# Three of four images through the experts as rows sorted by expert, in blocks of 128 rows

## What was changed

The tokens of images 0 to 2 (768, two experts each, 1536 rows) are written by indirect DMA to a DRAM buffer `rows_in`, sorted by expert: each expert has room for 768 rows there, and the buffer of 6144 rows of 1 KB is cleared first. A token's place is its rank within its expert, computed with matmuls against a triangular matrix. From the counts a table of 19 blocks of 128 rows is made (first row, expert). A block is loaded, transposed, split into high and low, multiplied with its expert's `w_in`, passed through gelu, transposed and split again, multiplied with `w_out`, and written to `rows_out`. The weights' address is a register that TensorE's queue loads from the table. In the end 12 indirect DMAs fetch the rows of 128 tokens each and VectorE adds them with their weights. Image 3 stays dense. The blocks come behind the attention of all images, because they need the routing of image 2. Some other work moves as well: the third pieces and two splits from VectorE to GpSimd, other PSUM banks, two V tiles instead of one, and 112 spin matmuls stay 112.

```diff
+R = B - 1
+CAP = R * N
+NB = (2 * CAP - E) // P + E
+ROWS = E * CAP
+XB = 4
+YG = 4
+CLEARS = 4
...
+            def clear_rows(i):
+                sp.wait_ge(s_zero, 1)
+                of = rows_in.rearrange("(n p a) d -> p n (a d)", p=P, a=NT)[:, ROWS // N // CLEARS * i:ROWS // N // CLEARS * (i + 1), :]
...
+                sp.dma_start(of, zeros).then_inc(d_zero, 16)
+            def block_in(j):
+                if j < XB:
+                    sp.wait_ge(s_tab, 1)
+                    sp.wait_ge(d_scat, 16 * R * NT * 2)
+                    sp.wait_ge(s_ST, H * R)
+                if j >= XB:
+                    sp.wait_ge(s_xbT, j - XB + 1)
+                row = sp.value_load(tab[0:1, 0, j:j + 1], min_val=0, max_val=ROWS - P)
+                sp.dma_start(xg[j % XB][:], rows_in[bass.ds(row, P), :]).then_inc(d_xg[j % XB], 16)
+            def block_out(j):
+                sp.wait_ge(s_y, j + 1)
+                sp.dma_start(rows_out[j * P:(j + 1) * P, :], yb[j % 2][:]).then_inc(d_y[j % 2], 16)
...
+            def send_rows(b):
...
+                for n in range(NT * 2):
+                    pool.indirect_dma_start(rows_in, bass.IndirectOffsetOnAxis(ap=pos[:, b, n:n + 1], axis=0),
+                                            x2[:, n // 2, :], None).then_inc(d_scat, 16)
+            def fetch_row(n):
+                b, of = n // (NT * 2), n % (NT * 2)
+                if n < YG:
+                    for i in range(2):
+                        pool.wait_ge(d_y[i], 16 * ((NB + 1 - i) // 2))
...
+                if n >= YG:
+                    pool.wait_ge(s_comb, n - YG + 1)
+                pool.indirect_dma_start(yg[n % YG][:], None, rows_out,
+                                        bass.IndirectOffsetOnAxis(ap=pos_out[:, b, of:of + 1], axis=0)).then_inc(d_yg[n % YG], 16)
...
+            def block_high(j):
+                act.wait_ge(s_xbT, j + 1)
...
+                act.activation(xb_hi[j % 2][:], ps_xb[:, 0:N].rearrange("p (c n) -> p c n", c=NC), ACT.Copy).then_inc(s_xbhi, 1)
+            def block_gelu(j):
+                act.wait_ge(s_bl1, j + 1)
...
+                act.activation(hg[j % 2][:], ps_bh[:, 0:N], ACT.Gelu_apprx_tanh).then_inc(s_bg, 1)
...
+            def block_low(j):
+                dve.wait_ge(s_xbhi, j + 1)
+                dve.tensor_tensor(xb_lo[j % 2][:], ps_xb[:, 0:N].rearrange("p (c n) -> p c n", c=NC),
+                                  xb_hi[j % 2][:].bitcast(F32), ALU.subtract).then_inc(s_xblo, 1)
...
+            def block_transposes(j):
+                pe.wait_ge(d_xg[j % XB], 16 * (j // XB + 1))
...
+                    pe.wait_ge(s_xblo, j)
+                for c in range(NC):
+                    mm = pe.transpose(ps_xb[:, c * P:(c + 1) * P], xg[j % XB][:, c * P:(c + 1) * P], ident)
+                mm.then_inc(s_xbT, 1)
+            def block_layer1(j):
+                pe.wait_ge(s_xblo, j + 1)
...
+                    pe.wait_ge(s_bg, j)
+                at_expert[0] = pe.value_load(tab[0:1, 1, j:j + 1], min_val=0, max_val=(E - 1) * D)
+                o = ps_bh[:, 0:D]
+                pe.matmul(o, ones_r[:], bias[:, bass.ds(at_expert[0], D)], start=True, stop=False)
+                for c in range(NC):
+                    w = wi_hi_flat[:, bass.ds(at_expert[0] + c * E * D, D)]
+                    pe.matmul(o, xb_hi[j % 2][:, c, :], w, start=False, stop=False)
+                    pe.matmul(o, xb_lo[j % 2][:, c, :], w, start=False, stop=False)
+                for c in range(NC):
+                    w = wi_lo_flat[:, bass.ds(at_expert[0] + c * E * D, D)]
+                    mm = pe.matmul(o, xb_hi[j % 2][:, c, :], w, start=False, stop=(c == NC - 1))
+                mm.then_inc(s_bl1, 1)
...
+            def block_layer2(j):
+                pe.wait_ge(s_hblo, j + 1)
...
+                    pe.wait_ge(s_y, j)
+                at_expert[1] = pe.value_load(tab[0:1, 1, j:j + 1], min_val=0, max_val=(E - 1) * D)
+                o = ps_y[:, 0:D]
...
+            block_transposes(4)
+            block_layer2(1)
+            block_layer1(4)
+            block_transposes(5)
+            hidden_transposes(3)
+            block_layer2(2)
+            block_transposes(6)
+            block_layer1(5)
...
+            layer2(3, 0)
+            block_layer2(16)
+            hidden_transposes(17)
+            block_layer1(18)
+            block_layer2(17)
+            hidden_transposes(18)
+            block_layer2(18)
             layer2(3, 1)
+            layer1(3, 4)
             layer2(3, 2)
             layer2(3, 3)
+            for e in range(5, 8):
+                layer1(3, e)
+            for e in range(4, 8):
                 layer2(3, e)
```

More of the change, by code:

```diff
@@ L82, in build @@
         warm = sb("warm", [P, 1])
-        wt = sb("wt", [KF, NF, D])
+        dense = ExitStack()
+        g = [dense.enter_context(nc.sbuf_tensor(f"g{i}", [P, NC, N], F32)) for i in range(2)]
+        dense.close()
         qk = sb("qk", [P, 4, N])
@@ L362, in _ @@
-            store(2)
+            stack(3, 0, 0)
+            stack(3, 1, 0)
+            stack(3, 0, 1)
+            load_b_in()
+            stack(3, 1, 1)
+            stack(3, 1, 2)
+            stack(3, 0, 2)
+            max_rows(2, 1)
+            max_rows(3, 0)
+            max_rows(3, 1)
+            block_in(0)
+            block_in(1)
+            bias_rows()
+            block_in(2)
+            block_in(4)
+            block_in(5)
+            block_in(3)
+            block_out(0)
@@ new lines, in _ @@
+            block_in(7)
+            block_in(6)
+            block_out(1)
+            for e in range(8, 11):
+                block_in(e)
+            for e in range(2, 6):
+                block_out(e)
+            block_in(11)
+            block_in(12)
+            block_in(14)
+            block_out(6)
+            block_in(13)
+            block_out(7)
+            block_out(8)
+            block_in(16)
+            block_in(15)
+            block_out(9)
+            block_out(10)
+            block_in(17)
@@ L363, in _ @@
+            block_out(11)
+            block_in(18)
+            block_out(13)
+            block_out(12)
+            for e in range(14, 19):
+                block_out(e)
+            for e in range(3):
+                store(e)
             store_last(0)
@@ L463, in _ @@
             norm_factors(0)
             norm_factors(1)
+            residual_factors(0)
+            residual_factors(1)
+            residual_scale(0)
+            third_piece(1, 0)
             wi_low(0)
-            residual_factors(0)
-            for e in range(1, 5):
-                wi_low(e)
+            wi_low(1)
+            third_piece(1, 1)
+            residual_bias(0)
+            b_out_low()
+            norm_factors(2)
+            zeros()
+            residual_scale(1)
+            zn_low(2)
@@ L504, in _ @@
[L504 to L521, removed]
@@ L522, in _ @@
-            g_low(2, 6)
+            wi_low(3)
+            third_piece(2, 0)
+            wo_low(4)
+            wi_low(4)
+            wi_low(5)
+            residual_factors(3)
+            norm_factors(3)
+            rsqrt(0)
+            zn_low(3)
+            wo_low(5)
+            gate_low(0)
+            third_piece(3, 0)
+            wi_low(6)
+            third_piece(3, 1)
+            send_rows(0)
+            rsqrt(1)
+            wo_low(6)
+            wo_low(7)
+            residual_scale(2)
@@ L523, in _ @@
+            residual_bias(2)
+            gate_low(1)
+            b_in_low()
+            send_rows(1)
+            rsqrt(2)
+            residual_scale(3)
+            gate_low(2)
+            send_rows(2)
+            residual_bias(3)
+            wi_low(7)
             rsqrt(3)
-            g_low(2, 7)
-            for e in range(7):
+            gate_low(3)
+            for e in range(4):
                 g_low(3, e)
+            fetch_row(0)
+            fetch_row(1)
+            g_low(3, 4)
@@ L528, in _ @@
+            for e in range(2, 5):
+                fetch_row(e)
+            g_low(3, 5)
+            for e in range(5, 8):
+                fetch_row(e)
+            g_low(3, 6)
+            for e in range(8, 12):
+                fetch_row(e)
         @block.scalar
@@ new lines, in order_matrix, with gate_high @@
+            def order_matrix():
+                act.wait_ge(d_route, 16)
+                act.activation(lower_b[:], lower, ACT.Copy)
+                act.activation(tri_b[:], tri, ACT.Copy).then_inc(s_tri, 1)
+            def gate_high(b):
+                act.wait_ge(s_gate, b + 1)
+                if b >= 1:
+                    act.wait_ge(s_gTp, b)
+                for i in (2, 0):
+                    last = act.activation(gate3[:, :, i * E:(i + 1) * E], gate[b % 2][:], ACT.Copy)
+                last.then_inc(s_g3, 1)
@@ L700, in _ @@
-            for h in range(4, 14):
+            exp(0, 4)
+            exp(0, 5)
+            order_matrix()
+            for h in range(6, 11):
                 exp(0, h)
```

(329 more changed lines are left out.)

1204 lines of the change are left out of this document (631 added, 573 removed).

## The program it belongs to

```python
logits = x2 @ router_w
probs = jax.nn.softmax(logits, axis=-1)
top_p, top_e = jax.lax.top_k(probs, K)          # K = 2 of E = 8
...
for e in range(E):
    m = (se == e)[:, None]
    h = h + jnp.where(m, jax.nn.gelu(xd @ w_in[e] + b_in[e]), 0.0)
for e in range(E):
    m = (se == e)[:, None]
    y = y + jnp.where(m, h @ w_out[e] + b_out[e], 0.0)
out = jnp.zeros((T, Dm), x.dtype).at[st].add(y * sp[:, None])
...
h = _L0_tok_ref(x, L0_tok_W, L0_tok_gamma)
h = h + _L0_attn_ref(_layernorm(h, axis=-1), ...)
h = h + _L0_ffn_ref(_layernorm(h, axis=-1), ...)
```

## The kernel as it stood

| | |
|---|---|
| time, median of 2 runs | 232.31 us (231.77 to 232.84) |
| the profiled execution: own time, span | 233.3 us, 231.8 us |
| PEld (weight loads) busy | 179.8 us, 78% |
| ScalarE (ACT) busy | 141.3 us, 61% |
| GpSimd (POOL) busy | 104.7 us, 45% |
| DMA moved | 15.19 MB, mean 66 GB/s |
| mean granted TensorE clock | 0.993 |

### Its profile

How to read it: one execution, slowest core, us unless ns; L and a number is a source line. 1 busy time by engine, 2 the same in 40 slices (tenths; PEclk the granted TensorE clock), 3 DMA queues, 4 the chain that set the end, 5 groups by cost and what they waited for, 6 DMA issues and landing times. The chain is left out here.

```text
span 231.8 us, 4769 instructions
## 1 busy us (share of the span) xinstructions
PE 215.1 (93%) x1784; PEld 179.8 (78%) x1784; DVE 144.8 (62%) x388; ACT 141.3 (61%) x272; POOL 104.7 (45%) x98
## 2 busy tenths in 40 slices
PE   7988668799899999999899999999999999899994
PEld 6868556455577899999688677989986389799994
DVE  1389759986866657678975615688864035633535
ACT  2225690488777955335628869845669795389651
POOL 8522460079711379894455300751430918234350
PEclk9999979999999999999999999999999999999999
DMA  6995943201000036200000004600010000010001
GB/s 167 382 419 231 241 118 92 71 2 46 20 2 3 4 88 170 76 1 0 0 5 1 3 2 132 188 1 3 0 47 6 0 3 0 0 48 0 3 0 47
DMA packets 10030, 15.19 MB, mean 66 GB/s; under 512 B 1056, under 2 KB 8552, under 8 KB 9752
## 3 DMA queue, kind: packets, MB, share of 16 engines
q1 hardware_dynamic: 8712, 13.28, 18.4%
q10 hardware_dynamic: 1296, 1.61, 2.5%
HBM read 7.45 MB, written 1.05 MB: 37 GB/s over the span
## 5 line engine op out<-in xcount | busy, mean ns | idle before, releaser
L428 POOL TENSOR_TENSOR g_lo<-stage_o,g_hi 128x512 fp32r<-128x512 f32 x31 | 39.9, 1291 | 63.7 <-ACT g_hi L662 56.9
L927 DVE TENSOR_REDUCE neg_max<-bank 128x2 f32<-128x512 f32 x64 | 42.0, 686 | 11.1 <-PE bank L1318 10.7
L616 ACT ACTIVATE probs<-bank 128x512 f32<-128x512 f32 x64 | 35.2, 593 | 9.0 <-PE bank L1350 8.6
L1244 PE MATMUL bank<-x2T_hi,wi_hi 128*128 128x256 f32 x128 | 37.7, 294 | 0.0
L957 DVE SCALAR_TENSOR_TENSOR stage_o<-bank,gate,stage_o 128x256 f32<-128x256 f32 x50 | 21.9, 479 | 23.9 <-PE bank L1480 23.1
L1244 PE MATMUL bank<-x2T_hi,wi_lo 128*128 128x256 f32 x128 | 36.0, 282 | 0.0
L1244 PE MATMUL bank<-x2T_lo,wi_hi 128*128 128x256 f32 x128 | 35.8, 280 | 0.0
L656 ACT ACTIVATE stage_o<-bank,cols 128x256 f32<-128x256 f32 x64 | 26.7, 470 | 6.8 <-PE bank L1244 6.7
L662 ACT ACTIVATE g_hi<-stage_o 128x512 fp32r<-128x512 f32 x32 | 20.2, 632 | 14.6 <-PE bank L1480 13.8
L1474 PE MATMUL bank<-wo_hi,g_hi 128*128 128x256 f32 x128 | 27.2, 294 | 0.7 <-DVE stage_o L957 0.5
L1318 PE MATMUL bank<-k_st,q_st 96*128 96x256 bf16 x128 | 24.2, 283 | 3.9 <-DMA k_st<-piece 1.9
(11 more groups left out here) (131 smaller groups left out, 423.4 us busy)
## 6 DMA issues: line engine op xcount, KB each, us to landing
q_st<-piece SPq DMA_DIRECT2D x24, 128.0 KB, 2.4
k_st<-piece SPq DMA_DIRECT2D x18, 128.0 KB, 2.7
wo_raw<-w_out_dram SPq DMA_DIRECT2D x1, 2048.0 KB, 13.1
wi_raw<-w_in_dram SPq DMA_DIRECT2D x1, 2048.0 KB, 18.8
xs<-xT_dram SPq DMA_DIRECT2D x4, 336.0 KB, 4.5
k_st<-piece ACTq DMA_DIRECT2D x6, 128.0 KB, 2.6
out_dram<-stage_o SPq DMA_DIRECT2D x3, 256.0 KB, 2.2
wa_raw<-w_attn_dram SPq DMA_DIRECT2D x1, 520.0 KB, 9.1
```

Source lines behind the costliest of these rows:

```text
L428: pool.tensor_tensor(g_lo[e % 2][:], g[e % 2][:], g_hi[e % 2][:].bitcast(F32), ALU.subtract).then_inc(s_glo, 1)
L616: act.activation(probs[:, h % (2 * G), :, :], both(ps_t[h % 2]), ACT.Exp, scale=SCALE).then_inc(s_exp, 1)
L927: dve.tensor_reduce(neg_max[:, :, h], both(ps_s[h % 2]), AX, ALU.max, negate=True).then_inc(s_max, 1)
L1244: mm = pe.matmul(o, w, x, start=(i == 0), stop=(i == len(pairs) - 1))
```

## Expected

TensorE was taken to bound the kernel before. Attention ending at 140 us, then image 3's projection and router 5, blocks 42, image 3's experts 23, waits 4 and end 3 gave 217 us, range 202 to 240.

## Timing with the edit

Slower: a run takes 18.2% more time than it did.

The changed kernel takes 274.98 us (median of 2 runs, 274.96 to 275.00) against 232.31 us: a ratio of 1.182, 95% interval 1.177 to 1.186. It is 42.7 us slower.

What follows compares the result with a forecast made beforehand.

Steps and rivals of the forecast that it cites:

- TensorE bounds the kernel before: Whole old kernel: TensorE, busy 215.1 of 231.8 us, sets the time; a net 26 us of its work leaves.
- 57 us of experts leave the attention stage, which could then end near 130 us, and near 140 for VectorE's sake: Attention stage: 480 matmuls, 57 us, go; TensorE alone would end it near 130 us, VectorE's load holds it at 140.
- 4 us of waits and 5 us of image 3's own work before the blocks: 9 us: Behind attention: image 3's projection and router about 5 us; waits for image 2's routing, scatter and first gather 4 us.
- 42 us for 19 blocks and 7 for the five expert layers of image 3 among them: 49 us: Block stage: 19 blocks take 42 us; image 3's dense experts, counted at 23 us in all, lie in the same stretch.
- the rival: Block stage: 38 register loads at 0.5 us and PSUM hand-overs at 0.3 us a block give 242 us; slower: chance 0.19.
- 0.165 us for a transpose: Blocks on TensorE: 76 transposes at 0.165 us each, 13 us in all.
- The fetches hide behind image 3's last experts: End of the kernel: fetching the 12 row tiles should run hidden behind image 3's last experts, with no time of its own.
- the 19 us of the forecast: After the last block: what remains of image 3's 23 us of experts, plus 3 us for the end.
- the matmuls that go and come: TensorE: 576 dense expert matmuls, 68 us, go; 247 block matmuls, 29 us, and 76 transposes, 13 us, come.
- ScalarE keeps up: Block stage: four ScalarE passes a block at about 0.47 us, 36 us in all, feed TensorE with little slack.

## Review

### Why the prediction was wrong

The forecast was 217 us, a gain of 15; measured were 275 us, a loss of 43. The main cause: **the dense expert matmuls of images 0 to 2 cost almost nothing where they stood, and the sorted path that replaces them stands in the open.** With all 576 of them left out of the old kernel it took 226.4 instead of 232.6 us, 6 us less. With the sorted blocks and their fetches left out of the changed kernel it took 210.5 instead of 275.0 us, 64.5 us less. Between these two reduced kernels lie 16 us, which the other changes gained as a bundle, all of it in the attention stage: its last exponential started at 153.0 us instead of 176.3. The account closes: 64.5 less 6.1 less 16.0 is 42.4 us, of 42.7 measured. The change gave up work that filled waits and put less work behind the attention stage, where only image 3's own experts ran beside it.

Of the 64.5 us, TensorE's register loads are 12.5 (the offsets as constants instead) and the fetches of the result rows with their additions 8.4 (left out). If the two gains add up, which was not tried, a kernel without either would take about 254 us, an estimate, and still be slower than the 232 us before. So these prices made the loss larger and did not make it.

By stage the four misses of the forecast add up too: attention ended 18 us later than forecast, the way to the first block took 8.5 us more, the blocks 21, the end 9, in all 56 us on 217: the measured span of 273.

Point by point, by the step of the forecast:

- **"TensorE bounds the kernel before", from its busy time of 215 of 232 us.** This step failed first. A busy TensorE was read as a bound one. The chain of waits that the forecast had read covers only the last 33 us, mostly expert matmuls, where that is true. In the attention stage the experts kept the engine busy while the heads had to wait for other engines, most of all VectorE: leaving the experts out opened 35 us of idle time (17 to 52) and shortened the kernel by 6 us. Busy time of small groups is mostly latency: a pair of score matmuls by itself is busy for 0.39 us, while 24 matmuls in a row take 0.118 us each. The Trainium skill, page "TensorE: Matmul & The Clock Gate", section "Single matmul latency", gives (398 + N) / 2.4 ns for one bf16 matmul at full clock, an estimate of 272 ns for 256 columns. The trace agrees: the median score matmul of the changed kernel, 256 columns in bf16, takes 274 ns.
- **57 us of experts leave the attention stage, which could then end near 130 us, and near 140 for VectorE's sake.** In the old order, the last exponential without those experts started at 176.3 us against 186.1: the removal is worth 10 us there, not 57. In the changed kernel it started at 157.8, 18 us later than forecast. It got that far by the rest of the bundle, not by the removal alone; the new order, in which the heads of images 2 and 3 start between those of the image before, is the likely part and was not tried alone. The first exponential came 20 us later than before (64.3 against 44.2), a start that the forecast had left where it was. 12 of the 20 us are there at the first maximum, while the long stretch at half clock begins only at about 49 us. These are the maxima of the kernel before, against 43.0 us for the first one of the changed kernel:

```profile
L927 DVE TENSOR_REDUCE neg_max<-bank x64: 670/685/695, 31.2 to 174.8; 128x2 f32<-128x512 f32 x64
```

  Added spin matmuls raised the clock from 0.66 to 0.94 between 40 and 70 us and left the last exponential at 157.0, so the low clock explains little of the time from first to last exponential, some 2 us (91.3 instead of 93.5). For the other 8 us the list shows that the transposes of the maxima stand behind 12 matmuls for image 2's q and k, which waited for a low part made by GpSimd and started at 55.25 us. That, the transfers of q and k into place and VectorE's order are candidates; none was tried, and the cause of the late start stays open.
- **4 us of waits and 5 us of image 3's own work before the blocks: 9 us.** It took 17.5 us. Projection and norms of image 3 and the routing of image 2 are chains across several engines, with TensorE idle or at half clock; with spins that brought the clock back the first block result came 4 us earlier.
- **42 us for 19 blocks and 7 for the five expert layers of image 3 among them: 49 us.** It took 70.0. The register loads are 11 of the 21 us too many: with the experts' offsets as constants the stage took 59.0 us and the kernel 12.5 us less. The forecast had named this cost, with 38 loads at 0.5 us, but in the rival and not in the sum; measured they are 0.3 us each. The other part of the rival, hand-overs through single PSUM banks at 0.3 us a block, is small in the waits: 2.7 us on VectorE in the changed kernel, and 2.1 us on VectorE and ScalarE with constants. With the loads gone a block takes about 2.5 us (50.6 us for 18 steps, less 5.7 us for four dense layers among them), not 2.2, which makes 6 us of the other 10; some 4 are left for start and end of the pipeline. One term inside was too high: the forecast took 0.165 us for a transpose from four that stood alone, and in the block stage a pair takes 0.22, 0.11 each.
- **The fetches hide behind image 3's last experts.** They do not: without them the kernel takes 8.4 us less, and what is then left after the last block, 19.6 us, is the 19 us of the forecast. GpSimd takes 0.95 us for each of 12 fetches and also makes the low parts of image 3's hidden rows, for which TensorE waited 2.8 us (0.7 without the fetches); the last fetch starts at 266.5 us, and landing, one addition and the store follow.
- **Right:** the matmuls that go and come (576 out, 323 in; with 23 more, net, for ranks, counts and smaller changes, 1784 become 1554), and that ScalarE keeps up, with passes of 0.38 us where 0.47 was forecast.

The range, 202 to 240 us, failed with the first step: it varied the price of the blocks, and never the price of the work that they replaced.

### What to carry to other kernels

Before counting removed work as gain, find out what it costs where it stands: leave it out and run. Here 68 us of matmuls were worth 6 us. A sparse version that needs all routing first is serial after the stage that used to hide the dense one, so compare its whole length, fill, gather and all, with that price and not with the matmuls saved. When a change is a bundle, measure its parts: the reworked attention stage was a gain of 16 us that the blocks buried. Whether blocks of the early images, put between the heads of the later ones, would hide as the dense experts did was not tried. Register loads on the queue of the engine that sets the pace cost their whole duration, and even in one go they need idle time: moved ahead of the blocks they gave back 4.3 us, the constants 12.5.

### What the runs showed of the hardware

- A register load from SBUF on TensorE's queue takes 0.30 us (median), and 19 of them in a row start 0.67 us apart. Single loads between matmul groups cost 0.33 us each: 38 replaced by constants gave 12.5 us. The Trainium skill, page "Runtime: NRT & Kernel Launch", section "Instruction fetch mechanics", states about 200 ns a register; its loads are those that the runtime inserts. The ones measured here, from SBUF, are longer, and for them the measurement counts.
- Matmuls whose address comes from a register ran at the pace of those with constant addresses: 50.7 against 50.6 us from the first block's result to the last, 18 steps.
- An indirect DMA of 128 rows of 1 KB occupied GpSimd for 0.95 us, and one right behind another started 1.25 us after it; the fetched rows landed 2.8 us after the issue (medians of 12).
- A low clock where TensorE waits for others cost little: with a granted clock of 0.66 from 40 to 70 us the exponentials took 93.5 us from first to last, with 0.94 91.3 us, and with 0.77 to 0.83 91.2 us.
